# Slot sums of an edge-attention stage on TensorE with the identity, instead of on VectorE

### What is the reference?

```python
h = jnp.maximum(_layernorm(x), 0.0)
w_m = (efeat @ W_msg + b_msg).reshape(E, 16, 16)
w_a = (efeat @ W_attn + b_attn).reshape(E, 16, 16)
h_src = h[src][:, :, None]
e1, e2 = w_m * h_src, w_a * h_src
seg_max = jax.ops.segment_max(e2, dst, num_segments=N)
ex = jnp.exp(e2 - seg_max[dst])
denom = jax.ops.segment_sum(ex, dst, num_segments=N)
ft = jax.ops.segment_sum(e1 * (ex / denom[dst]), dst, num_segments=N)
x = x + ft.sum(axis=1)
```

### What was edited?

The slots of a step are added by four matmuls with the identity that accumulate into one of two PSUM banks; `accumulate` reads that bank. The ring of product banks shrinks from eight to six: four for VectorE, two for ScalarE. VectorE's products become five operations instead of four, each of which waits for the sums that free its buffer, and they move behind the subtractions. The state and shift parts of a row become two tiles and two DRAM tables, each stored by its own DMA. The initial block, the merge and the final gather follow the two tables.

```diff
+    VOPS = [(0, 4, 0), (4, 6, 0), (8, 10, 2), (10, 12, 0), (16, 18, 2)]
+    EARLY, LATE3, LATE4 = (6, 7), (12, 13, 14, 15), (18, 19)
+    BYACT = [*EARLY, *LATE3, *LATE4]
...
+    NV, NS = len(VOPS), len(BYACT)
+    VBANKS = 4
...
-        wps = ctx.enter_context(nc.psum_tensor("wps", [P, BANKS, 2 * CH], F32))
+        wps = ctx.enter_context(nc.psum_tensor("wps", [P, VBANKS + 2, 2 * CH], F32))
+        sums = ctx.enter_context(nc.psum_tensor("slot_sums", [P, 2, 2 * CH], F32))
...
             @block.tensor
             def _(pe):
+                def product(u, s, bank):
+                    g, k = s // SLOTS, s % SLOTS * KE
+                    nc.tensor.matmul(wps[:, bank, :], ef[u][k:k + KM, g * P:(g + 1) * P],
+                                     w[k:k + KM, :], start=True, stop=True).then_inc(a_mult, 1)
+                def for_dve(u, b, n, free):
+                    pe.wait_ge(a_read_v, b * NV + free)
+                    s0, s1, bank = VOPS[n]
+                    for s in range(s0, s1):
+                        product(u, s, bank + s - s0)
+                def for_act(u, b, slots):
+                    for s in slots:
+                        n = BYACT.index(s)
+                        pe.wait_ge(a_read_s, b * NS + (NS + n - 1))
+                        product(u, s, VBANKS + n % 2)
+                def summed(u, b, g):
+                    pe.wait_ge(a_weighed, b * BG + (g + 1))
+                    pe.wait_ge(a_acc, b * BG + (g + 1))
+                    for c in range(SLOTS):
+                        ins = nc.tensor.matmul(sums[:, (u + g) % 2, :], ident[:, :], e[u][:, g * SLOTS + c, :],
+                                               start=(c == 0), stop=(c == SLOTS - 1))
+                    ins.then_inc(a_sum, 1)
+                def period(u, b, before):
+                    def add(g):
+                        if before is not None:
+                            summed(u, before, g)
+                    for_dve(u, b, 0, NV)
+                    add(0)
+                    add(1)
+                    for_act(u, b, (6, 7))
+                    add(2)
+                    for_dve(u, b, 1, NV + 1)
+                    for_dve(u, b, 2, NV + 1)
+                    add(3)
+                    for_dve(u, b, 3, NV + 2)
+                    for_act(u, b, (12, 13))
+                    add(4)
+                    for_dve(u, b, 4, NV + 3)
+                    for_act(u, b, (14, 15))
+                    for_act(u, b, (18, 19))
...
                 def turn(u, b, gathered):
-                    act.wait_ge(a_e, b + 1)
                     act.wait_ge(a_gather[1 - u], gathered)
+                    act.wait_ge(a_sum, b * BG + 2)
                     multiply(1 - u, b + 1, EARLY)
                     exponentials(u, b)
-                    multiply(1 - u, b + 1, LATE)
+                    act.wait_ge(a_sum, b * BG + 4)
+                    multiply(1 - u, b + 1, LATE3)
+                    act.wait_ge(a_sum, b * BG + 5)
+                    multiply(1 - u, b + 1, LATE4)
...
-                def weigh(v, u, b):
+                def weigh(v, u, b, stored):
...
-                    halved = []
                     for g in range(BG):
-                        v.wait(weighed[g])
-                        halved.append(v.add(nc.vector.tensor_tensor(
-                            group[:, g, 0:half], group[:, g, 0:half], group[:, g, half:2 * half], ALU.add)))
+                        nc.vector.tensor_tensor(both[:, g, :, 1, :], both[:, g, :, 0, :],
+                                                both[:, g, :, 1, :], ALU.mult).then_inc(a_weighed, 1)
...
-                    for g in range(BG):
-                        v.wait(halved[g])
-                        v.add(nc.vector.tensor_tensor(group[:, g, 0:half // 2], group[:, g, 0:half // 2],
-                                                      group[:, g, half // 2:half], ALU.add))
...
+                def accumulate(u, b, g):
+                    total = sums[:, (u + g) % 2, :]
+                    dve.wait_ge(a_sum, b * BG + (BG + g + 1))
+                    dve.wait_ge(a_acc, b * BG + (g + 2))
...
                     for g in range(BG):
                         if shifted is not None:
                             v.wait(shifted)
-                        shifted = v.add(up(u, g))
...
+                        shifted = up(v, u, g)
+                        if g < 2:
+                            accumulate(1 - u, b - 1, g)
                     v.wait(shifted)
...
+                    downs(v, u, b)
+                    rescale(u)
                     if more:
-                        dve.sem_inc(a_e, 1)
                         dve.wait_ge(a_gather[1 - u], (i + (1 + u)) * GM)
-                        multiply(1 - u, b + 1, 0)
-                        multiply(1 - u, b + 1, 1)
-                    shifts_out(v, u, b, more)
+                    def next_block(n, g):
+                        if more:
+                            multiply(1 - u, b + 1, n, b * BG + (g + 1))
+                    subtract(u, 4)
+                    subtract(u, 3)
+                    accumulate(1 - u, b - 1, 2)
+                    subtract(u, 2)
+                    next_block(0, 0)
+                    subtract(u, 1)
+                    subtract(u, 0)
+                    next_block(1, 1)
+                    accumulate(1 - u, b - 1, 3)
+                    next_block(2, 2)
+                    next_block(3, 2)
+                    accumulate(1 - u, b - 1, 4)
+                    next_block(4, 4)
```

More of the change, by code:

```diff
@@ L128, in program @@
             "h_table": dram("h_table", [NPAD + 1, F], F32),
-            "rows": dram("rows", [GTOTAL + 1, ROW], F32),
+            "rows_state": dram("rows_state", [GTOTAL + 1, 2 * CH], F32),
+            "rows_shift": dram("rows_shift", [GTOTAL, CH], F32),
         }
@@ L1199, in _ @@
                 sp.wait_ge(r_blank, 2)
-                sp.dma_start(d["rows"][GTOTAL:GTOTAL + 1, :], blank[:, :]).then_inc(r_st, 16)
+                sp.dma_start(d["rows_state"][GTOTAL:GTOTAL + 1, :], blank[:, :]).then_inc(r_st, 16)
                 sp.wait_ge(r_h, 1)
@@ L1345, in attention_edges @@
 def attention_edges(nc, io, keep, d, sem, marks, lastrow):
[L1351 to L1357, removed]
+    src, ident = keep["src"], keep["ident"]
+    VOPS = [(0, 4, 0), (4, 6, 0), (8, 10, 2), (10, 12, 0), (16, 18, 2)]
+    EARLY, LATE3, LATE4 = (6, 7), (12, 13, 14, 15), (18, 19)
+    BYACT = [*EARLY, *LATE3, *LATE4]
+    ORDER = [0, 1, 2, 3, 6, 7, 4, 5, 8, 9, 10, 11, 12, 13, 16, 17, 14, 15, 18, 19]
+    NV, NS = len(VOPS), len(BYACT)
+    VBANKS = 4
     NM = 2
-    assert BG == 5 and SLOTS == 4
+    assert BG == 5 and SLOTS == 4 and sorted(ORDER) == list(range(BLK))
     with ExitStack() as ctx:
@@ L1372, in attention_edges @@
         e = [sb(f"e{u}", [P, BLK, 2 * CH]) for u in range(2)]
-        rows = [sb(f"rows{u}", [P, BG, ROW]) for u in range(2)]
+        states = [sb(f"states{u}", [P, BG, 2 * CH]) for u in range(2)]
+        shifts = [sb(f"shifts{u}", [P, BG, CH]) for u in range(2)]
         scale = [sb(f"scale{u}", [P, CH]) for u in range(2)]
         pairs = sb("pairs", [P, BG, 2 * F, F])
-        wps = ctx.enter_context(nc.psum_tensor("wps", [P, BANKS, 2 * CH], F32))
-        a_w, a_mult, a_read_v, a_read_s, a_e, a_sub, a_exp, a_rows, a_step, a_go = (
-            sem("a_" + s) for s in "w mult read_v read_s e sub exp rows step go".split())
+        wps = ctx.enter_context(nc.psum_tensor("wps", [P, VBANKS + 2, 2 * CH], F32))
+        sums = ctx.enter_context(nc.psum_tensor("slot_sums", [P, 2, 2 * CH], F32))
+        a_w, a_mult, a_read_v, a_read_s, a_sub, a_exp, a_weighed, a_sum, a_acc, a_shift, a_last, a_step, a_go = (
+            sem("a_" + s) for s in "w mult read_v read_s sub exp weighed sum acc shift last step go".split())
         a_gix = [sem("a_gix0"), sem("a_gix1")]
@@ L1381, in attention_edges @@
         a_gather = [sem("a_gather0"), sem("a_gather1")]
+        a_kept = [sem("a_kept0"), sem("a_kept1")]
         a_stored = [sem("a_stored0"), sem("a_stored1")]
         GM = 16 * BLK
-        rows_t = d["rows"][0:GTOTAL, :].rearrange("(p j) c -> p j c", p=P)
+        shifts_t = d["rows_shift"].rearrange("(p j) c -> p j c", p=P)
+        states_t = d["rows_state"][0:GTOTAL, :].rearrange("(p j) c -> p j c", p=P)
         ef_t = d["ef_order"].rearrange("k g p -> k (g p)")
         src_t = src[:, :, :].rearrange("p g c -> p (g c)")
-        def bank(u, s):
-            return BANKS // 2 * ((u * BG + s // SLOTS) % 2) + s % SLOTS
         def all_e2(u, g0, g1):
@@ L1401, in cols, with made @@
             return slice(b * n, (b + 1) * n) if isinstance(b, int) else bass.ds(b * n, n)
+        def made(s):
+            return ORDER.index(s) + 1
         with nc.Block() as block:
@@ L1411, in features, with store_shifts, store_states @@
                     sp.dma_start(ef[u][:, :], ef_t[:, cols(b, BG * P)]).then_inc(a_ef[u], 16)
-                def store(u, b):
```

(157 more changed lines are left out.)

35 lines of the change are left out of this document (11 added, 24 removed).

### What does the profiler show before the change?

How to read it: one execution, slowest core, us unless ns; L and a number is a source line. 1 busy time by engine, 2 the same in 40 slices (tenths; PEclk the granted TensorE clock), 3 DMA queues, 4 the chain that set the end, 5 groups by cost and what they waited for, 6 DMA issues and landing times. The chain is left out here.

```text
span 3482.1 us, 36539 instructions
## 1 busy us (share of the span) xinstructions
PE 1601.0 (46%) x6090; PEld 580.2 (17%) x6090; DVE 2711.3 (78%) x4517; ACT 1881.9 (54%) x7322; POOL 1552.3 (45%) x1219
## 2 busy tenths in 40 slices
PE   1887878867738699742222222222222222222200
PEld 0111111234425355320000000000000000000000
DVE  5999999641113454117999999999999999999977
ACT  2888888300001111107776777777677777767720
POOL 3000000037663000027767776776777777677502
PEclk9755565768757899865555555555555555555555
DMA  0000000012224544201111211111121111112112
GB/s 15 0 0 0 0 0 0 2 41 88 86 83 121 177 143 141 79 18 39 57 57 57 71 66 57 60 57 57 57 74 63 59 58 57 57 57 76 55 50 82
DMA packets 115859, 201.47 MB, mean 58 GB/s; under 512 B 54423, under 2 KB 75816, under 8 KB 109936
## 3 DMA queue, kind: packets, MB, share of 16 engines
q1 hardware_dynamic: 77856, 170.52, 13.8%
q0 software_dynamic: 37968, 30.56, 4.5%
HBM read 72.73 MB, written 128.30 MB: 58 GB/s over the span
## 5 line engine op out<-in xcount | busy, mean ns | idle before, releaser
L1442 POOL DMA_INDIRECT hs<-h_table,gix x880 | 1258.6, 1430 | 499.6 <-issue 250.9
L1493 ACT ACTIVATE e<-wps,hs 128x32 f32<-128x32 f32 x5632 | 1014.3, 602 | 231.9 <-DVEq L1669 186.7
L1482 PE MATMUL wps<-w_edge,ef 18*128 18x512 f32 x1760 | 459.5, 1135 | 1335.3 <-ACT e L1493 791.3
L356 PE MATMUL acc<-q_hot,lo_hot 128*128 128x400 bf16 x1200 | 471.2, 497 | 130.4 <-DVE q_hot L326 67.5
L1482 PEld LDWEIGHTS wps<-w_edge,ef 18*128 18x128 f32 x1760 | 114.0, 306 | 1679.3 <-ACT e L1493 769.1
L310 ACT ACTIVATE lo_hot<-lane,loT 128x128 bf16<-128x128 f32 x1200 | 353.7, 387 | 19.6 <-PE acc L356 19.4
L335 DVE TENSOR_TENSOR edges<-acc,edges 128x400 f32 x600 | 336.6, 561 | 22.5 <-PE acc L356 16.7
L326 DVE TENSOR_SCALAR q_hot<-qcol,qT 128x400 bf16<-128x400 bf16 x1200 | 324.1, 310 | 5.3 <-issue 4.1
L1530 DVE TENSOR_TENSOR e<-wps,hs 128x2048 f32<-128x2048 f32 (+1 forms) x176 | 304.9, 1753 | 19.3 <-DVE rows L1604 12.8
L1504 ACT ACTIVATE e<-e 128x1024 f32<-128x1024 f32 x220 | 234.2, 1070 | 123.1 <-DVE e L1571 114.4
L496 POOL IOTA q_laneI<- 128x256 int32 x1 | 0.3, 342 | 669.7 <-ACTq L493 669.7
(11 more groups left out here) (300 smaller groups left out, 1919.4 us busy)
## 6 DMA issues: line engine op xcount, KB each, us to landing
rows<-rows SPq DMA_DIRECT2D x44, 1920.0 KB
edges_order<-got SPq DMA_DIRECT2D x56, 256.0 KB, 2.6
got_order<-edges_order SPq DMA_DIRECT2D x56, 256.0 KB, 2.9
ef_order<-efT SPq DMA_DIRECT2D x56, 256.0 KB, 3.0
hs<-h_table,gix POOLq DMA_INDIRECT x880
ef<-ef_order SPq DMA_DIRECT2D x44, 320.0 KB, 2.8
msg<-m_parts SPq DMA_DIRECT2D x10, 480.0 KB, 5.0
msg_parts<-msg SPq DMA_DIRECT2D x2, 2400.0 KB, 11.1
```

What stands on the lines that cost most here:

```text
L356: ins = nc.tensor.matmul(acc[:, k % BANKS, 0:QW], lo_hot[:, k // UNROLL, s, k % UNROLL, :], q_hot[:, k % QRING, s, :], start=(s == 0), sto ...
L1442: nc.gpsimd.indirect_dma_start(out=hs[u][:, s, :], out_offset=None, in_=d["h_table"], in_offset=bass.IndirectOffsetOnAxis(ap=gix[u][:, s:s ...
L1482: nc.tensor.matmul(wps[:, bank(u, s), :], ef[u][k:k + KM, g * P:(g + 1) * P], w[k:k + KM, :], start=True, stop=True).then_inc(a_mult, 1)
L1493: ins = nc.scalar.mul(e[u][:, s, at], wps[:, bank(u, s), at], hs[u][:, s, f:f + 1])
```

### How fast was the old version?

| what | value |
|---|---|
| time, median of 3 runs | 3481.75 us (3481.6 to 3483.91) |
| profiled execution: time, span | 3483.89 us, 3482.1 us |
| busy over the span: PE, DVE, ACT, POOL | 1601.0, 2711.3, 1881.9, 1552.3 us |
| attention stage, 2400 to 2800 us: busy of 400 us: PE, DVE, ACT, POOL | 102.44, 392.58, 289.76, 287.80 us |
| granted TensorE clock, 2400 to 2800 us | 0.50 |
| granted TensorE clock, 1400 to 1480 us (an earlier layer) | 0.89 |
| start of VectorE's first weighing in two blocks that follow each other | 2500.81 and 2541.37 us |

### Faster or slower?

Change in run time: +7.3%.

The changed kernel takes 3735.7 us (median of 8 runs, 3732.6 to 3740.3) against 3481.6 us before: a ratio of 1.0733, 95% interval 1.0721 to 1.0745, so 254 us slower.

A forecast was written before the change was run, and what follows sets the result against it. A loop through ScalarE, VectorE and TensorE was taken to bound the attention stage: 17.2 + 14.6 + 9.6 = 41.4 us per block against 40.5, times 44, about 40 us more: 3520 us, range 3400 to 3610.

The forecast's parts named there:

- The direction: Whole kernel: slower, about 40 us more; chances slower 0.55, faster 0.37, within 0.2% 0.08.
- the VectorE term of this loop: Attention stage, VectorE from second maximum to end of first four-slot product: 14.6 us per block, against 19.1 us before.
- VectorE's relief: Attention stage: VectorE's work falls to about 31.8 us per block; alone that would save 388 us, which was not expected.
- 17.2 us of late slots on ScalarE: Attention stage, each block: ScalarE's six late slots take 17.23 us of the loop through three engines.
- 9.6 us on TensorE between VectorE's product and the late slots: Attention stage, each block: products and step 3's four-matmul sum take about 9.6 us before the next late slots.
- the burst would begin at half clock and rise within it: TensorE after idling several microseconds, before the late slots: clock starts at half and rises, giving about 9.6 us.
- the bounds of 6.3 and 12 us: TensorE's burst before the late slots: 6.3 us if all at full clock, 12 us if all at half.

### Why was the prediction wrong?

**The direction was right, the time was not.** The forecast was 38 us slower, with a range up to 128 us slower; the measured time was 254 us slower. The forecast added up a loop: ScalarE's late slots, then VectorE up to its first product of four slots for the next block (the four-slot product), then a burst of TensorE's work up to the next late slots. The step that failed is the VectorE term of this loop. It runs from VectorE's second maximum in a block to the end of the four-slot product; it was put at 14.6 us and took 18.6 us on average, because the waits for the sums of steps 0 and 1, 4.0 us, were put at nothing. They are most of the 5.2 us by which the measured block (46.63 us) exceeds the forecast one (41.4 us).

**That VectorE's relief would not set the time: right.** VectorE's work per block fell from about 39.8 us (392.58 of 400 us, at 40.58 us per block) to 31.9 us, where 31.8 us was forecast; the block nevertheless grew from 40.58 to 46.63 us. That the level fits so well is partly luck: the fall is 7.9 us, and the forecast of 388 us over 44 blocks had reckoned with 8.8 us.

**17.2 us of late slots on ScalarE: right.** 17.25 us.

**14.6 us on VectorE, from the second maximum to the end of the next four-slot product: wrong.** It took 19.2 us in the block that the timelines show, the longest of a cycle of three, and 18.6 us on average. The work was counted rightly, but not the waits in it: 2.26 and 2.35 us in that block for the sums of steps 0 and 1. The prediction followed TensorE's order only between the four-slot product and the late slots, not at the end of a block. There, TensorE must issue the products of slots 18 and 19 first, and each of these waits for ScalarE to read a bank of its ring of two. The sums of steps 0 and 1, whose operands were ready from about 2545.7 us on, began at 2553.89 and took 10.11 us. With slots 18 and 19 in other banks, so that these sums came first, this stretch measured 14.4 us, and the kernel 3568.3 us, 167 us less. That kernel, which no longer has the waits and keeps the sum of step 3 where the forecast had it, takes 42.67 us per block, still 2.1 us more than before: that the direction came out right was not luck.

**9.6 us on TensorE between VectorE's product and the late slots: 1.1 us too little on average.** It took 10.9 us in the block shown and 10.7 us on average. That the burst would begin at half clock and rise within it was right. The windows of the kernel after (stretch, PE, PEld, DVE, ACT, POOL, clock, DMA share, GB/s) show it:

```profile
2527.00:2532.00 5.00, 4.22 (x9) 1.68 (x10) 4.15 (x4) 2.11 (x2) 4.08 (x4) 0.50 0.07 7
2532.00:2537.00 5.00, 5.00 (x8) 1.78 (x6) 0.00 (x0) 0.00 (x0) 3.78 (x5) 0.60 0.07 7
2537.00:2543.00 6.00, 6.00 (x23) 2.06 (x22) 3.76 (x4) 4.40 (x26) 0.16 (x1) 1.00 0.01 1
...
2553.00:2558.00 5.00, 5.00 (x7) 1.85 (x6) 2.93 (x4) 2.85 (x16) 1.26 (x1) 0.50 0.22 66
```

0.50 is 1.2 GHz and 1.00 is 2.4 GHz. After 6.56 us of idleness TensorE works at 0.50, and is at 1.00 some 9 us later. The sums of steps 0 and 1 begin at 0.50 as well (from 2553 on). Part of the shortfall is price and not clock: the forecast gave this burst 6.3 us at full clock, and in blocks of a run in which the clock did stay at 1.00 it took 6.84 us. How the bounds of 6.3 and 12 us were had was not said. At the prices that the forecast stated for a matmul, 0.83 us at full and 1.66 us at half clock, seven products (slots 4, 5 and 8 to 12) and a sum of four would be 9.1 and 18.3 us; the bounds fit only if products cost less, as they did: four ran in 1.14 us at a clock of 1.00, where a sum of four took 3.70 us.

**The main cause of the outcome.** The sums themselves are not too much for TensorE: with the same 20 float32 sum matmuls per block, the kernel takes 3386.3 us once the sum of step 3 is issued ahead of products that wait for VectorE, and the sums of steps 0 and 1 ahead of what waits for ScalarE. That is 349 us less than the change as made, and 95 us less than the kernel before. Either edit alone gives 167 us. So the change is slower because TensorE's program puts ready sums behind products that wait for other engines, and these sums then run while VectorE and ScalarE wait for them.

The clock makes it worse, because the sums run after idle time, at half clock at first: with six added matmuls in the idle time ahead of the burst, the changed kernel took 3633.95 us, 102 us less. In that run the clock still fell within the burst in more than half of the blocks. By an estimate from measured rows, the full clock throughout would give back 4 to 7 us per block, where 6.05 us were lost, so it might have undone the loss by itself; that was not run. The mended order needs no full clock: its products after the four-slot product still run at 0.50. The two shares overlap, since a sum moved into the idle time also keeps TensorE busier; how much of the 167 us of the early sum is clock was not separated.

**What also changed and was not tested alone.** Products that once lay ready in eight banks are now made after VectorE frees its part of a ring of six. In the kernel with both orders mended, TensorE's products still stand for 5.70 us after the four-slot product, and the block takes 38.37 us although VectorE's work is about 31.4 us of it (327.25 of 400 us busy). What two more banks would give back wasn't run.

### What carries over to other kernels?

When work moves to an engine with room, write down that engine's whole instruction order over one period of the loop, and at each instruction the event that it waits for; a ready instruction behind a waiting one can cost most of its length in the loop, even on an engine that is busy only three quarters of the time (a sum of 5.9 us, moved into idle time, gave back 4.0 us per block). Check the order at the seam of two periods as carefully as in the middle: here each of the two places cost 167 us. And put the length of a moved operation into the sum at the clock that the engine will have after the idle time just before it, not at the mean clock of the stage.

### What did the runs show of the hardware that had not been expected?

GpSimd's issues of indirect DMAs became faster, though the change doesn't touch them: 880 of them took 1258.6 us before (mean 1430 ns) and 955.2 us after (1085 ns). In the kernel before, issues during VectorE's weighing and slot additions took 1.96 to 1.97 us (2542.62 to 2551.70), some during its subtractions 1.87 to 1.97 us (2532.35, 2534.52), and many others 0.94 us, also the one that began together with the weighing at 2541.37; the timeline before:

```profile
2541.37 0.94 POOL L1442 DMA_INDIRECT hs<-h_table,gix  x1 [0.30 <-DVE e L1530]
2542.62 1.96 POOL L1442 DMA_INDIRECT hs<-h_table,gix  x1 [0.30 <-issue]
2544.89 1.97 POOL L1442 DMA_INDIRECT hs<-h_table,gix  x1 [0.30 <-issue]
```

After the change, TensorE's sums run beside them, VectorE's additions are gone, and GpSimd idles through much of the weighing. The Trainium skill, GPSIMD Engine Reference, section "1. Specifications", names contention on the SBUF interfaces with VectorE instructions that have two SBUF inputs; weighing and additions have two, and the trace agrees in so far as the slow issues lie within them, though not with the issue at 2541.37; no run tested it alone. The shorter issues bought no time that the block shows: in the kernel after, GpSimd is idle for 1039.9 us ahead of these issues, 766.8 us of it until ScalarE has read the gathered features.

With the changed kernel, blocks aren't alike: their lengths repeat in a cycle of three (47.1, 47.6, 45.2 us), while before they were 40.56 to 40.62 us. The program's loop repeats every two blocks, so the cycle is not the program's. In the two kernels with one mended order, blocks alternate by twos (42.29 and 43.04 us; 42.10 and 43.23 us). The granted clock goes with it: after the four-slot products that end at 2527.72, 2575.11 and 2621.19, it reached 1.00 some 8.3, 8.7 and 7.0 us later, and the late slots began after 10.88, 11.07 and 10.23 us, in the same order. Why the cycle has three blocks wasn't tested.
